# Transposing the input first, loading the first attention group inside the projections, and masking the second layer's scores on VectorE

### What is the reference?

```python
xn = layernorm(x)                                   # x: 2 x 1024 x 512
# differential attention: 32 heads of 16, 8 key/value heads, two score maps per head
s1, s2 = rope(q1) @ rope(k1).T / 4 + causal, rope(q2) @ rope(k2).T / 4 + causal
attn = (softmax(s1) - lam * softmax(s2)) @ v * (1 - LAMBDA_INIT)
# second layer: 16 heads of 32
h1 = rmsnorm(xn) * ln1_w
scores = where(tril, (h1 @ Wq.T) @ (h1 @ Wk.T).T / sqrt(32), lowest)
mod = 0.1 * tanh((softmax(scores) @ (h1 @ Wv.T)) @ Wo.T @ A)
h = rmsnorm(xn) * ln2_w
gate = silu(h @ W_in.T + mod * (h @ A) @ B)
out = x + attn @ wo.T + xn + (gate * (h @ W_up.T)) @ W_down.T
```

### What was edited?

Three parts. At the start TensorE transposes the first chunk before it sums the second layer's weights, and VectorE copies these sums after its normalisation work. The staging buffers `xin`, `xn` and `parts` now share memory with a stack that outlives the projection block, so that the queries and keys of group 0 are loaded during the last chunk, in two halves; the projection block no longer waits for its last stores, and `set_rows(0)` is issued before `load(3)`. In the second layer the score masks leave TensorE: VectorE reduces the columns left of each diagonal block as before, and for each diagonal block and map adds the mask and takes the minimum of the negated sum in one instruction, which also writes the block back.

```diff
+FIRST_LOAD = {(PLAIN, 1): 0, (PLAIN, 4): 1}
...
+            def first_load(h):
+                if h == 0:
+                    for n in range(PARTS):
+                        sp.wait_ge(q_stored[n], 16 * (NCH // 2) * TILES // PARTS)
+                    sp.wait_ge(resid_stored, 16 * NCH)
+                    sp.wait_ge(turned, NCH * 2 * KT)
+                load_half(sp, first_layer(scr, v0, None), 0, h, first_stack, first_loaded, ones_dram)
...
+                    if unit in FIRST_LOAD and ch + 1 == NCH:
+                        first_load(FIRST_LOAD[unit])
...
-            sp.wait_ge(resid_stored, 16 * NCH)
-            for n in range(PARTS):
-                sp.wait_ge(q_stored[n], 16 * NCH * TILES // PARTS)
...
+            pe.wait_ge(ident_ready, 1)
+            turn(0, False)
             pe.wait_ge(small_loaded, 48)
...
             mm.then_inc(woa_summed, 1)
-            pe.wait_ge(ident_ready, 1)
-            turn(0, False)
...
             weight_low(1)
-            dve.wait_ge(woa_zeroed, 1)
-            dve.wait_ge(woa_summed, 1)
-            for j in range(P // D1):
-                rows = slice(j * D1, (j + 1) * D1)
-                nc.vector.tensor_copy(woa[rows, :, j, :], ps_woa[rows]).then_inc(woa_ready, 1)
             for k in range(KT):
                 turned_low(0, XN, k)
             weight_low(2)
             weight_low(3)
             rms_stats(0)
             rms_norm(0)
+            dve.wait_ge(woa_zeroed, 1)
+            dve.wait_ge(woa_summed, 1)
+            for j in range(P // D1):
+                rows = slice(j * D1, (j + 1) * D1)
+                nc.vector.tensor_copy(woa[rows, :, j, :], ps_woa[rows]).then_inc(woa_ready, 1)
...
+def load_half(sp, lay, g, h, stack, loaded, ones_rows):
+    maps = MAPS // lay.tiles
+    base = P // 2 * h
+    for n, (a, c) in enumerate(PASSES):
+        at = slice(base + n * lay.d, base + (n + 1) * lay.d)
...
+        sp.dma_start(f32(stack[at, 0:maps]), q_src.rearrange("(m d) n -> d m n", m=maps)).then_inc(loaded, 16)
+        sp.dma_start(f32(stack[at, MAPS:MAPS + lay.kmaps]),
+                     k_src.rearrange("(m d) n -> d m n", m=lay.kmaps)).then_inc(loaded, 16)
...
-            load(0)
             load(1)
             load(2)
+            set_rows(0)
             load(3)
-            set_rows(0)
...
-                mm = nc.tensor.matmul(ps_s[:, bank_s + j, to:to + width], q, k, start=True, stop=diagonal is None)
-                if diagonal is None and j == PAIRS - 1:
+                masked = diagonal is not None and lay.differential
+                mm = nc.tensor.matmul(ps_s[:, bank_s + j, to:to + width], q, k, start=True, stop=not masked)
+                if not masked and j == PAIRS - 1 and part == len(parts) - 1:
                     mm.then_inc(filled, 1)
...
-                if part >= len(parts) or parts[part][4] is None or a >= lay.tiles:
+                if part >= len(parts) or parts[part][4] is None or not lay.differential:
                     return
...
-                if len(parts) == 1:
+                if parts[0][4] is not None and not layer_of(g).differential:
+                    for _, _, _, col, diagonal in parts:
+                        if diagonal > col:
+                            segments = (diagonal - col) // P if len(parts) > 1 else 1
+                            nc.vector.tensor_reduce(tops[:, par, maps, to + col // P:to + col // P + segments],
+                                                    ps_s[:, bank:bank + 2, col:diagonal].rearrange("p m (s n) -> p m s n",
+                                                                                                   s=segments),
+                                                    AX.X, ALU.max, negate=True)
+                        for j in range(PAIRS):
+                            block, at = ps_s[:, bank + j, diagonal:diagonal + P], to + (diagonal if len(parts) > 1 else P) // P
+                            low = nc.vector.tensor_tensor_reduce(block, block, mask_b, -1.0, LEAST, ALU.add, ALU.min,
+                                                                 tops[:, par, PAIRS * h + j, at:at + 1])
+                    low.then_inc(freed, 1)
+                elif len(parts) == 1:
...
+            first_at, row = aligned(nc), 4 * S
+            first_stack = values.enter_context(nc.sbuf_tensor("first_stack", [P, 2 * MAPS, S], F32R))
...
+            xin = nc.alloc_sbuf_tensor_at("xin", [P, TT, H], F32, offset=first_at)
+            xn = nc.alloc_sbuf_tensor_at("xn", [P, TT, H], F32, offset=first_at + MAPS * row)
+            parts = [nc.alloc_sbuf_tensor_at(f"q_parts{n}", [P, 2, CH], F32R, offset=first_at + (2 + n % 2 + n // 2 * MAPS) * row)
+                     for n in range(PARTS)]
```

More of the change, by code:

```diff
@@ L99, with project_block @@
 HALF_COLS = 4 * P + 2 * HP
-def project_block(nc, ins, scr, w0, w1, wp, raw0, raw1, v0, v1, ident, neg_lambda, ones_dram, masks_dram):
+def project_block(nc, ins, scr, w0, w1, wp, raw0, raw1, v0, v1, xin, xn, parts, ident, neg_lambda, ones_dram, masks_dram,
+                  first_stack, first_loaded, q_stored):
     with ExitStack() as ctx:
@@ L117, in project_block @@
         ln2 = sb("ln2", [P, KT])
-        xin = sb("xin", [P, TT, H])
-        xn = sb("xn", [P, TT, H])
         stats = sb("stats", [P, TT, 6])
@@ L146, in project_block @@
         qr = sb("q_rot", [P, 2, CH])
-        parts = sb("q_parts", [P, PARTS, 2, CH], F32R)
         pj = psum("pj", [P, PJ, CH])
@@ L195, in project_block @@
         plain_lo = sem("plain_lo")
-        q_stored = [sem(f"q_stored{n}") for n in range(PARTS)]
         block = ctx.enter_context(nc.Block())
@@ L279, in tile_store @@
                     dst = dst[b * H + m * P:b * H + (m + 1) * P, :, col:col + CH]
-                sp.dma_start(dst, f32(parts[:, slot])).then_inc(q_stored[slot], 16)
+                sp.dma_start(dst, f32(parts[slot][:])).then_inc(q_stored[slot], 16)
             def h_store(ch, k):
@@ L441, in plain_high @@
                 slot = parts_slot(tile_no(ch, (PLAIN, t)))
-                nc.scalar.copy(parts[:, slot, HI], pj[:, u % PJ]).then_inc(plain_hi, 1)
+                nc.scalar.copy(parts[slot][:, HI], pj[:, u % PJ]).then_inc(plain_hi, 1)
             def rope_high(ch, t):
@@ L447, in rope_high @@
                 slot = parts_slot(tile_no(ch, (ROPE, t)))
-                nc.scalar.copy(parts[:, slot, HI], qc[:, r % 3]).then_inc(rope_hi, 1)
+                nc.scalar.copy(parts[slot][:, HI], qc[:, r % 3]).then_inc(rope_hi, 1)
             def read_values(ch, unit):
@@ L590, in plain_low @@
                 dve.wait_ge(plain_hi, n)
-                nc.vector.tensor_tensor(parts[:, slot, LO], pj[:, u % PJ], f32(parts[:, slot, HI]), ALU.subtract).then_inc(plain_lo, 1)
+                nc.vector.tensor_tensor(parts[slot][:, LO], pj[:, u % PJ], f32(parts[slot][:, HI]), ALU.subtract).then_inc(plain_lo, 1)
                 dve.wait_ge(plain_lo, n)
@@ L711, in rope_low @@
                 pool.wait_ge(rope_hi, r + 1)
-                nc.gpsimd.tensor_tensor(parts[:, slot, LO], qc[:, r % 3], f32(parts[:, slot, HI]), ALU.subtract).then_inc(rope_lo, 1)
+                nc.gpsimd.tensor_tensor(parts[slot][:, LO], qc[:, r % 3], f32(parts[slot][:, HI]), ALU.subtract).then_inc(rope_lo, 1)
             for t in range(TT):
@@ L808, in __init__, with first_layer, attention_block @@
         self.q_scr, self.k_scr, self.v, self.out = q_scr, k_scr, v, out
-def attention_block(nc, layers, ones_rows, neg_lambda, ident, masks_dram):
+def load_half(sp, lay, g, h, stack, loaded, ones_rows):
[3 more added lines that the diff above has]
+        at = slice(base + n * lay.d, base + (n + 1) * lay.d)
+        if lay.differential:
+            pair, s = g // 2, g % 2
+            q0 = (pair * MAPS + h * maps) * lay.d
+            q_src = lay.q_scr[q0:q0 + maps * lay.d, s, a, :]
+            k_src = lay.k_scr[pair * lay.d:(pair + 1) * lay.d, s, c, :]
+        else:
+            q0 = (g - lay.first) * MAPS * lay.d
+            q_src = lay.q_scr[q0:q0 + maps * lay.d, a, :]
+            k_src = lay.k_scr[q0:q0 + maps * lay.d, c, :]
+        sp.dma_start(f32(stack[at, 0:maps]), q_src.rearrange("(m d) n -> d m n", m=maps)).then_inc(loaded, 16)
+        sp.dma_start(f32(stack[at, MAPS:MAPS + lay.kmaps]),
+                     k_src.rearrange("(m d) n -> d m n", m=lay.kmaps)).then_inc(loaded, 16)
+    if ones_rows is not None:
+        top = base + lay.top_row
+        sp.dma_start(f32(stack[top:top + 2, MAPS:MAPS + lay.kmaps]), ones_rows[:, 0:lay.kmaps]).then_inc(loaded, 16)
+def first_layer(scr, v, out):
+    return Layer(0, 2 * B * NKV, D0, 2, 1.0 / math.sqrt(D0), True, scr["q0"], scr["k0"], v, out)
+def attention_block(nc, layers, ones_rows, neg_lambda, ident, masks_dram, first_stack, first_loaded, tiles_stored):
     GROUPS = layers[1].first + layers[1].groups
@@ L849, in psum @@
             return ctx.enter_context(nc.psum_tensor(f"att_{name}", shape, F32))
-        qst = sb("q_stack", [P, RING, MAPS, S], F32R)
```

(42 more changed lines are left out.)

### What did one profiled run look like?

How to read it: one execution, slowest core, us unless ns; L and a number is a source line. 1 busy time by engine, 2 the same in 40 slices (tenths; PEclk the granted TensorE clock), 3 DMA queues, 4 the chain that set the end, 5 groups by cost and what they waited for, 6 DMA issues and landing times. The chain is left out here.

```text
span 2244.0 us, 40903 instructions
## 1 busy us (share of the span) xinstructions
PE 2118.1 (94%) x16776; PEld 1416.1 (63%) x16776; DVE 1427.6 (64%) x1861; ACT 1016.9 (45%) x1853; POOL 244.5 (11%) x228
## 2 busy tenths in 40 slices
PE   6999969999999999999999999999787999999999
PEld 6888845555555555555555555555475888888887
DVE  7687647877787888788778766665154444443443
ACT  4433314666676677666677655656411101111100
POOL 3464420000000000000000000000001111111111
PEclk9999976999999999999999999999898999999999
DMA  5655481233333333223334535320541000000002
GB/s 212 230 187 196 180 196 28 42 48 49 50 50 49 50 47 45 44 43 45 49 47 85 120 66 121 74 57 9 213 181 38 29 29 28 28 0 28 28 1 75
DMA packets 96136, 173.82 MB, mean 77 GB/s; under 512 B 30808, under 2 KB 43896, under 8 KB 94984
## 3 DMA queue, kind: packets, MB, share of 16 engines
q1 hardware_dynamic: 95968, 171.43, 31.4%
HBM read 108.43 MB, written 61.11 MB: 76 GB/s over the span
## 5 line engine op out<-in xcount | busy, mean ns | idle before, releaser
L1185 ACT ACTIVATE att_probs<-att_scores_t 128x512 f32<-128x512 f32 x1440 | 781.9, 601 | 439.3 <-PE att_scores_t L1094 322.3
L1025 PE MATMUL att_scores<-att_k_stack,att_q_stack 48*128 48x512 f32 (+5 forms) x1920 | 681.7, 420 | 49.6 <-DVE att_neg_tops L1226 19.8
L1078 PE MATMUL att_scores_t<-att_q_stack,att_k_stack 50*128 50x512 f32 (+5 forms) x1920 | 699.1, 423 | 10.6 <-ACT att_probs L1185 9.9
L1223 DVE TENSOR_REDUCE att_neg_tops<-att_scores 128x2 f32<-128x1024 f32 x480 | 564.5, 1220 | 100.1 <-PE att_scores L1025 58.7
L1078 PEld LDWEIGHTS att_scores_t<-att_q_stack,att_k_stack 50*128 50x128 f32 (+1 forms) x1920 | 349.2, 188 | 255.2 <-ACT att_probs L1185 182.0
L1025 PEld LDWEIGHTS att_scores<-att_k_stack,att_q_stack 48*128 48x128 f32 (+1 forms) x1920 | 353.7, 192 | 107.7 <-DVE att_neg_tops L1223 42.5
L1226 DVE TENSOR_REDUCE att_neg_tops<-att_scores 128x8 f32<-128x1024 f32 x240 | 293.4, 1224 | 168.3 <-PE att_scores L1041 166.4
L1132 PE MATMUL att_out<-att_probs,att_v_stack 128*32 128x512 f32 (+3 forms) x3840 | 384.7, 496 | 0.0
L1691 PE MATMUL ps_gate_up<-ht_all,win 128*128 128x512 f32 x1536 | 366.0, 391 | 16.3 <-DVE win L1767 16.3
L1691 PEld LDWEIGHTS ps_gate_up<-ht_all,win 128*128 128x128 f32 x1536 | 289.8, 189 | 76.9 <-issue 16.5
L1041 PE MATMUL att_scores<-att_masks 64*128 64x64 bf16 (+1 forms) x2304 | 295.9, 201 | 0.0
(11 more groups left out here) (134 smaller groups left out, 1606.2 us busy)
## 6 DMA issues: line engine op xcount, KB each, us to landing
q_parts<-q_parts SPq DMA_DIRECT2D x48, 512.0 KB, 2.8
att_q_stack<-q_parts SPq DMA_DIRECT2D x192, 128.0 KB
k_parts<-q_parts SPq DMA_DIRECT2D x24, 512.0 KB, 3.8
att_k_stack<-k_parts SPq DMA_DIRECT2D x192, 64.0 KB
att_q_stack<-q_parts SPq DMA_DIRECT2D x24, 512.0 KB
att_k_stack<-k_parts SPq DMA_DIRECT2D x24, 512.0 KB
h_parts<-ht SPq DMA_DIRECT2D x16, 512.0 KB, 4.5
ht_all<-h_parts SPq DMA_DIRECT2D x2, 4096.0 KB, 24.3
```

The lines of the kernel that those rows point to most:

```text
L1025: mm = nc.tensor.matmul(ps_s[:, bank_s + j, to:to + width], q, k, start=True, stop=diagonal is None)
L1078: mm = nc.tensor.matmul(ps_t[:, n % BANKS, to:to + width], k, q, start=True, stop=diagonal is None)
L1185: nc.scalar.activation(probs[:, (NS * g + s) % PROBS, map_of(g, s, e)], ps_t[:, n % BANKS], ACT.Exp, scale=layer_of(g).scale).then_inc(exp ...
L1223: nc.vector.tensor_reduce(tops[:, par, maps, to], ps_s[:, bank:bank + 2], AX.X, ALU.max, negate=True).then_inc(freed, 1)
```

### What were the times without the change?

| what | value |
| --- | --- |
| three runs | 2250.21, 2253.98, 2255.75 us |
| profiled execution | 2245.81 us, span 2244.0 us |
| busy share of the span | PE 94%, DVE 64%, ACT 45%, POOL 11% |
| first sums of the second layer's output weights on PE | 16.01 to 23.02 us, after the load of `wv_rows` |
| first projection on PE | from 31.65 us |
| last projection on PE ends, first score matmul starts | 301.84 us, 319.73 us |
| first instruction of the attention block on any engine | 307.04 us |
| granted TensorE clock, 330 to 360 us | 0.50 |
| granted TensorE clock, 360 to 380 us and 380 to 400 us | 0.68, 1.00 |
| second layer, 1300 to 1350 us: busy | PE 49.24, DVE 34.08, ACT 28.41 us |
| second layer, per group | 32 score-mask matmuls, about 38 us |

### What was predicted before the run?

Limits: group 0's operands between blocks, TensorE in the second layer (49.24 of 50 us busy), weight sums and their copies at the start. 12 - 2 + 12 - 1.5, about 21 us less: 2233 us, from 2217 to 2247 us.

### What happened to the run time?

Run time went down by 0.73%.

The changed kernel takes 2235.85 us, the median of four runs (2232.57 to 2240.16), against 2252.14 us for the kernel before on the same chip: ratio 0.9927, 95% interval 0.9903 to 0.9951. Timed again on another chip it took 2231.66 us (2230.40 to 2234.59) against 2250.99 us: ratio 0.9910, interval 0.9881 to 0.9939. It is faster by 16 to 19 us, 0.7 to 0.9% of the time.

The account below looks back on a forecast made before the run.

Parts of the forecast that it names:

- The seam: Between the blocks: first score matmul about 6 us after the last projection instead of 17.9 us, about 12 us less.
- delayed stores: In the projection block: seven loads in each half delay staging-buffer stores ScalarE already waits 11.1 us on; 2 us taken back.
- the rest of the loads hides: After the first score matmul: VectorE's unchanged maxima set the pace until the exponentials start, so remaining loads cost nothing.
- The price of a mask matmul: Second layer, TensorE: about 0.09 us for one mask, taken as 0.07; 18 us gained for 256.
- What VectorE takes back: Second layer: VectorE catches TensorE in steps with two-part units; 6 us taken back, leaving 12 us.
- VectorE's load: Second layer: masked units grow from 1.22 to 1.5-2.0 us, some 5 us a group; VectorE near 31 of 36 us.
- The forecast's worst case: Masked minimum costs twice the estimate: VectorE about 40 us a group against 38, layer loses some 16 us; about 2260 us.
- The start: Kernel start: weight sums' copies move behind normalisation and ScalarE waits for the weight product before scaling input; 1.5 us lost.
- The clock, counted as nothing: At the pause between the blocks: the shorter pause may leave the clock higher; counted as nothing.

### Why was the prediction right?

The change is worth 16 us (2252.14 to 2235.85 us; 19 us on another chip). Two of its three parts bring it, and the larger is the second layer's masks on VectorE. Between the same two points around that layer the kernel before took 413.23 us and the changed kernel 404.57 us, 8.7 us less, and every trace with these masks on VectorE is shorter by 8.4 to 8.8 us to TensorE's last attention matmul than those with them on TensorE. The other part is the early load of group 0, which brought 6.3 us at the seam, the stretch between the last projection and the first score matmul, in a trace without a disturbance. With the masks put back on TensorE the kernel took 2246.86 us; with group 0 loaded after the seam again 2245.57 us; kernels with both parts took 2231.4 to 2235.9 us.

The two parts do not add. On the chip of those two runs the kernel before took 2250.05 us, so the early load without the masks is worth 3.2 us, not clear of the noise, and the masks without the early load 4.5 us (each with the new start), but both together, with the loads placed somewhat sooner, 14.4 us. In the traces the second layer gains the same either way; what differs is the time from the seam to GpSimd's copy of values for group 2, which marks the attention block's progress. This copy came at 396.32 us in the kernel before, at 399.77 us with the late load, at 396.28 us with the masks back on TensorE, and at 390.12 us in the changed kernel.

The forecast of 2233 us came from 10 us at the seam, 12 us for the masks and 1.5 us lost at the start. The signs and the order of size held; both gains were put too high.

**The seam.** The prediction had TensorE idle 6 us after the last projection, and then took 2 us back for delayed stores, so that 10 us remained. It idled 10.3 us (17.9 us before), so that 7.6 us remained, 6.4 us after the later end of the projections. The step that failed is that the projection block would end sooner once it no longer waits for its last stores. It ended 5.2 us after the last projection, as before: the loads now share the end of the last chunk with the stores (the DMA engines stood at 0.93 of their time from 280 to 300 us, 0.62 before), ScalarE waited 4.0 us for its last staging buffer, and the last tile went out as late as ever. The constants of the masks, issued only then, took another 5.1 us to land. Placing the loads sooner in the chunk did not help: the projections stalled instead and ended some 2 us later, and the first score matmul stayed at 313.1 us.

**That the rest of the loads hides** held: the first exponential came 6.4 us sooner, the whole lead at the first score matmul.

**The price of a mask matmul.** TensorE issues four matmuls in turn at a diagonal block: a score matmul for the maxima, one for the exponentials, and the mask of each. The prediction read 0.65 us for these four against 0.47 us for two score matmuls without masks, called that 0.09 us a mask and took 0.07, 18 us in all. The term was put too high: with the maxima's masks left out and VectorE's work as before, a group shrank from 36.15 to 34.46 us, 0.053 us a mask, and the whole layer, its first groups included, by 15.5 us. What failed is the division by two. With the mask before the exponentials alone the step takes 0.60 us, so one mask costs 0.13 us and a second beside it only 0.05 us, and it was the second that went. That fits a load of the next float32 weights (about 190 ns in the profile) which a short mask matmul does not cover, and which is waited for whether one mask stands there or two; no run separates this cause from others. The Trainium skill says of such a stream in "TensorE: Matmul & The Clock Gate", section "Back-to-back issue gap": "the per-MM spacing is set by *both* ops", the weight load and the matmul. The trace agrees: two mask matmuls of the same 128 columns add 0.13 and 0.05 us, so the columns alone do not set the spacing.

**What VectorE takes back.** The prediction took 6 us, for VectorE catching up with TensorE in the steps with two-part units, those with two diagonal blocks in one PSUM slot. By the traces it was 6.9 us: a group of the changed kernel is 0.94 us longer than one without any such mask. The mechanism was right: TensorE waits for a PSUM slot in two places of a group, 1.18 and 0.44 us, where 0.68 us and nothing remain when VectorE reduces each unit in one instruction. The prediction did not see that TensorE already waited 0.76 us in the first place in the kernel before. Both waits end with a masked minimum, and only two slots lie between the engines. The first comes where two-part units follow each other, as forecast; the second comes behind units with one diagonal block, right after VectorE's closing work for the previous group. VectorE's load was put too high, at 5 us more and near 31 of 36 us a group: it was busy 152.36 of 200 us, 27.0 us a group (23.8 before), so it stands idle for a quarter of the time and still holds TensorE up. The forecast's worst case set VectorE against 38 us a group; a group took 36.15 us.

**The start.** 1.5 us lost were forecast; the last projection ended 1.2 to 1.3 us later than with the old start, and the medians of the two, 2231.66 and 2231.37 us, do not differ clear of the noise.

**The clock, counted as nothing.** It fell to half at the seam in all kernels, with a pause of 8 us as with one of 18 us, and came back between about 366 and 382 us. When it comes back moves the time by as much as the seam does: two kernels with the same work up to there had the copy for group 2 at 390.1 and at 396.3 us, against 396.3 us before. So how much of the seam's 6.3 us a single run keeps depends on that moment, and this is a term that the sum left out. That something is kept on the whole rests on the times: ten runs with the early load lay between 2231.5 and 2237.3 us, ten with the late load between 2240.4 and 2249.9 us. How much is kept against the kernel before is open: 3.2 us by the medians with the masks on TensorE, 5.7 us if 8.7 us of the 14.4 us are the layer's. That the forecast of 21 us less lies as near as this to the measured 16 to 19 us is therefore in part luck: the clock alone moved a trace by 6 us.

### What carries over to other kernels?

Price a short matmul in a stream by leaving it out, not by dividing the price of two: here one mask cost 0.13 us and a second beside it 0.05 us. When work moves to an engine with time to spare, look at the step in which it comes bunched and at the number of slots between the engines, not at its busy share: here an engine idle for a quarter of the time took back almost half of a gain (6.9 of 15.5 us). Test two parts of a change one at a time against the kernel before as well as against the changed one: here 3.2 and 4.5 us alone, and 14.4 us together, showed that one part's gain is not steady. And a load moved ahead of a seam competes with the stores that end the stage, so ask what else is issued only after the seam; here small constants, loaded last, set the start.

### What did the hardware show that was not expected?

TensorE's clock stayed at half (0.50, 1.2 GHz) from the seam to between about 366 and 382 us, although its records show it busy 5.00 of 5.00 us from 360 to 365 us. The changed kernel and the one with the second layer's masks put back on TensorE run the same work up to there, and the second got the clock back about 15 us after the first. In the changed kernel's first trace it fell to half once more, at about 534 us, some 3 us after a wait of TensorE of 1.18 us began, and returned at about 551 us; a wait as long stands in each group of the second layer with the clock at 1.00 from 1300 to 1500 us, so the wait alone does not explain it. The Trainium skill, in "TensorE: Matmul & The Clock Gate", section "What's actually happening", lets the clock follow how busy the engine has recently been; the fall at the pause agrees with that (0.51 from 305 to 310 us, after an end of work at 302.9 us), and what decided the return these runs do not show.

The masked minimum on 128 columns is two records, 311 ns and 141 ns, but they overlap: on the timeline one follows the other by 0.20 to 0.25 us, less than the 0.28 us that a line through two plain instructions (1224 ns for 1024 columns, 418 ns for 256) gave before the run.
